# Vocabulary layer norm moved to VectorE and ScalarE, halves stored on arrival, attention spread, keys ahead of the second remainder

## The diff under test

GpSimd keeps only the zeroing of the vocabulary's row 0. VectorE makes the two sums of the layer norm, as one reduction each, at three places of the plan. ScalarE centres and scales the rows, 35 activations each. The raw halves are stored once they are there, the normalized ones when they are done. The attention's beats reach until 55 instead of 75 units before the plan's end. After the sort the keys are handled between the first and the second remainder, ScalarE copies the codes ahead of the third piece, and VectorE waits for the third piece after the mending instead of before it.

```diff
-        plan.append((42.0, "vocabulary", 0))
+        plan += [(17.0, "vocabulary sum", 0), (33.0, "vocabulary squares", 0), (38.5, "vocabulary", 0)]
         BEAT0 = 75.0
-        BEAT = (t - 75.0 - BEAT0) / (PAIRS + 1)
+        BEAT = (t - 55.0 - BEAT0) / (PAIRS + 1)
...
-            sp.wait_ge(vocab_done, 1)
-            for n in range(2):
-                for m in range(2):
+            for m in range(2):
+                if m == 0:
+                    sp.wait_ge(vocab_zero, 1)
+                    sp.wait_ge(vocab_rest, 16)
+                else:
+                    sp.wait_ge(vocab_done, 1)
+                for n in range(2):
                     half, to = slice(m * D, (m + 1) * D), slice((m ^ n) * D, ((m ^ n) + 1) * D)
...
-            def sum_rows(of, to):
-                zeroed.step(pool.tensor_tensor(vtree, of[:, :, 0:D // 2], of[:, :, D // 2:D], ALU.add))
-                for d in (16, 8, 4, 2):
-                    zeroed.step(pool.tensor_tensor(vtree[:, :, 0:d], vtree[:, :, 0:d], vtree[:, :, d:2 * d], ALU.add))
-                return pool.tensor_tensor(to, vtree[:, :, 0], vtree[:, :, 1], ALU.add)
-
-            pool.wait_ge(vocab_in, 16)
-            pool.wait_ge(vocab_rest, 16)
-            zeroed.step(pool.memset(vrow[0:1, 0, 0:D], 0.0))
-            zeroed.step(sum_rows(vrow[:, :, 0:D], vsum[:, 0, :]))
-            zeroed.step(pool.tensor_scalar(vsum[:, 1, :], vsum[:, 0, :], -1.0 / D, None, ALU.mult))
-            pool.tensor_tensor(vrow[:, :, D:2 * D], vrow[:, :, 0:D],
-                               vsum[:, 1, :].unsqueeze(2).broadcast_to([P, VB + 1, D]), ALU.add).then_inc(vocab_mid, 1)
...
-            pool.wait_ge(vocab_sq, 1)
-            sum_rows(vsq, vsum[:, 2, :]).then_inc(vocab_var, 1)
+            pool.wait_ge(vocab_in, 16)
+            pool.memset(vrow[0:1, 0, 0:D], 0.0).then_inc(vocab_zero, 1)
...
-            pool.wait_ge(vocab_rstd, 1)
-            pool.tensor_tensor(vrow[:, :, D:2 * D], vrow[:, :, D:2 * D],
-                               vsum[:, 3, :].unsqueeze(2).broadcast_to([P, VB + 1, D]), ALU.mult).then_inc(vocab_done, 1)
...
             act.wait_ge(vocab_mid, 1)
+            for n in range(VB + 1):
+                m = act.activation(vrow[:, n, D:2 * D], vrow[:, n, 0:D], ACT.Identity, bias=vsum[:, 1, n:n + 1])
+            m.then_inc(vocab_centred, 1)
+            act.wait_ge(vocab_centred, 1)
             act.activation(vsq[:, :, :], vrow[:, :, D:2 * D], ACT.Square).then_inc(vocab_sq, 1)
...
+            act.wait_ge(vocab_rstd, 1)
+            for n in range(VB + 1):
+                m = act.activation(vrow[:, n, D:2 * D], vrow[:, n, D:2 * D], ACT.Copy, scale=vsum[:, 3, n:n + 1])
+            m.then_inc(vocab_done, 1)
...
             act.wait_ge(table_back, 16)
-            for k in range(PIECES):
-                if k >= 1:
-                    act.wait_ge(rest_ready, k)
+            bf16_piece(0)
+            act.wait_ge(rest_ready, 1)
+            bf16_piece(1)
...
             act.activation(code_own[:, 4 * P:OWN * P], ps_att[0][:, 0:P], ACT.Copy).then_inc(code_kept, 1)
+            act.wait_ge(rest_ready, 2)
+            bf16_piece(2)
...
+                if what == "vocabulary sum":
+                    dve.wait_ge(vocab_zero, 1)
+                    dve.wait_ge(vocab_rest, 16)
+                    V.tensor_reduce(vsum[:, 0, :], vrow[:, :, 0:D], AX.X, ALU.add).then_inc(vocab_summed, 1)
+                    dve.wait_ge(vocab_summed, 1)
+                    V.tensor_scalar(vsum[:, 1, :], vsum[:, 0, :], -1.0 / D, None, ALU.mult).then_inc(vocab_mid, 1)
+                if what == "vocabulary squares":
+                    dve.wait_ge(vocab_sq, 1)
+                    V.tensor_reduce(vsum[:, 2, :], vsq, AX.X, ALU.add).then_inc(vocab_var, 1)
...
-            for k in range(2):
+            def take_off(k):
                 dve.wait_ge(piece_ready, k + 1)
...
+            take_off(0)
...
             pre.mark(V.tensor_copy(low_code[:, :, :], by_batch))
+            take_off(1)
             dve.wait_ge(gidx_ready, 2)
             pre.step(V.tensor_scalar(srt_s, srt_s, 2 * EDGE - 1, EDGE, ALU.bitwise_and, ALU.bitwise_xor))
...
-            dve.wait_ge(piece_ready, PIECES)
             mending.step(V.tensor_scalar(first_self, srt_s, float(FLAG), float(LANE), ALU.is_lt, ALU.mult))
...
+            dve.wait_ge(piece_ready, PIECES)
             pre.step(V.tensor_scalar(digit_i, edge_dst, 7, None, ALU.logical_shift_right))
```

More of the change, by code:

```diff
@@ L143, in build @@
         vsq = big[:, 4608:4608 + (VB + 1) * D].rearrange("p (j f) -> p j f", f=D)
-        vtree = big[:, 6912:6912 + (VB + 1) * D // 2].rearrange("p (j f) -> p j f", f=D // 2)
         y_ring = big[:, :].rearrange("p (s k f) -> p s k f", s=2, k=16)
@@ L292, in build @@
         vocab_mid = sem("vocab_mid")
+        vocab_zero = sem("vocab_zero")
+        vocab_summed = sem("vocab_summed")
+        vocab_centred = sem("vocab_centred")
         vocab_sq = sem("vocab_sq")
@@ L943, in _, with bf16_piece @@
                     act.activation(std[:, :], mv[:, :, 1], ACT.Sqrt, bias=eps[:, 0:1]).then_inc(std_ready, 1)
-            act.wait_ge(table_back, 16)
-            for k in range(PIECES):
-                if k >= 1:
-                    act.wait_ge(rest_ready, k)
+            def bf16_piece(k):
                 for h in range(HD):
@@ L951, in _ @@
                 m.then_inc(piece_ready, 1)
+            act.wait_ge(table_back, 16)
+            bf16_piece(0)
+            act.wait_ge(rest_ready, 1)
+            bf16_piece(1)
             act.wait_ge(ffn_in, 16 * 3)
@@ L1199, in _ @@
             dve.wait_ge(keys_in[1], 16)
+            dve.wait_ge(rest_ready, 1)
             own = srt_s.rearrange("p (i c) -> p i c", c=CH)[:, :, 0:OWN]
```

## The program it belongs to

```python
h = where(x != 0, W.T[x], 0)                        # 16384 tokens, 64 wide
n = layernorm(h)
h = h + sigmoid((n @ q_weight) @ n.T) @ n           # within each row of 256 tokens
n2 = layernorm(h)
hg = n2 @ W_gat                                     # 4 heads x 4 experts
e = leaky_relu(a_src[src] + a_dst[dst], 0.2)        # one per edge and head
alpha = segment softmax of e over dst
agg = segment_sum(hg[src] * alpha, dst) + b_gat
scores = mean over heads of layernorm(agg) * gamma + beta
w = softmax(top 2 of scores)
out = h + sum_e w_e * (gelu(n2 @ W1[e] + b1[e]) @ W2[e] + b2[e])
```

## Baseline

| what | value |
| --- | --- |
| time, median of 3 runs | 2844.52 us (2838.86 to 2844.96) |
| the profiled execution's own time | 2841.15 us |
| its span | 2839.4 us |
| VectorE busy, 150 to 200 us | 49.25 of 50 us |
| TensorE busy, 700 to 2500 us | 1742.47 of 1800 us |
| sum of 1280 elements a partition on VectorE (L1263), mean | 1420 ns |
| four normalizing activations of 128x64 on ScalarE (L922), in one merged row | 1.43 us |
| last store of the vocabulary's rows issued until | 83.80 us |
| node table back in SBUF, first piece copied by ScalarE | 516.76 to 525.70 us |
| last exchange of the sort | 584.53 to 587.02 us |
| remainder of a piece on VectorE (L1190); copy of a piece on ScalarE (L950) | 3.85 us; 8.77 to 9.02 us |
| mending (L1216 to L1230); digits (L1232 to L1235) on VectorE | 613.18 to 620.42; 620.34 to 625.23 us |
| first one-hots of the loop (L1241) | 626.67 us |

### Profiler output for the unedited kernel

How to read it: one execution, slowest core, us unless ns; L and a number is a source line. 1 busy time by engine, 2 the same in 40 slices (tenths; PEclk the granted TensorE clock), 3 DMA queues, 4 the chain that set the end, 5 groups by cost and what they waited for, 6 DMA issues and landing times. The chain is left out here.

```text
span 2839.4 us, 53985 instructions
## 1 busy us (share of the span) xinstructions
PE 2232.1 (79%) x19601; PEld 1926.0 (68%) x19601; DVE 2382.5 (84%) x5888; ACT 917.6 (32%) x1685; POOL 1867.0 (66%) x1876
## 2 busy tenths in 40 slices
PE   0566767119999999999999999999999999998000
PEld 0355555118888888888888888888888888887000
DVE  9899999977888888888888888888888888887476
ACT  0355555132322323322232323222222322232254
POOL 6543331047777777777777777777777777777574
PEclk9957766559999999999999999999999999999555
DMA  2211110111222222222222222222222222221343
GB/s 77 71 27 25 28 24 17 33 59 43 65 51 54 62 55 53 58 59 53 53 64 51 54 58 58 51 54 59 58 51 54 61 55 54 58 59 36 110 120 94
DMA packets 185642, 158.36 MB, mean 56 GB/s; under 512 B 87184, under 2 KB 164416, under 8 KB 184032
## 3 DMA queue, kind: packets, MB, share of 16 engines
q1 hardware_dynamic: 109600, 115.42, 13.5%
q0 software_dynamic: 58464, 35.81, 8.5%
q10 hardware_dynamic: 17392, 4.35, 0.7%
HBM read 99.57 MB, written 55.87 MB: 55 GB/s over the span
## 5 line engine op out<-in xcount | busy, mean ns | idle before, releaser
L698 POOL DMA_INDIRECT key_b<-node_table,src_i x1568 | 1538.2, 981 | 478.1 <-issue 478.1
L815 PE MATMUL ps_sort<-piece,work 128*128 128x256 bf16 x12288 | 1408.0, 273 | 14.9 <-DVE work L1241 14.9
L815 PEld LDWEIGHTS ps_sort<-piece,work 128*128 128x128 bf16 x12288 | 1190.7, 98 | 190.9 <-issue 57.8
L981 ACT ACTIVATE ex<-expo 128x136 f32<-128x136 f32 x128 | 40.5, 316 | 1242.9 <-DVE expo L1320 1242.9
L1340 DVE TENSOR_TENSOR shared<-iota,shared 128x1024 bf16<-128x1024 bf16 x512 | 319.6, 682 | 0.0
L676 POOL DMA_INDIRECT shared<-vocabulary_rows,ids x128 | 152.9, 1194 | 236.6 <-DVE X L1155 185.1
L815 PE MATMUL ps_att<-piece,work 128*128 128x256 bf16 x2304 | 267.0, 273 | 0.0
L1241 DVE TENSOR_SCALAR work<-near_code 128x640 bf16<-128x640 bf16 (+1 forms) x1024 | 255.3, 321 | 0.0
L1258 DVE TENSOR_TENSOR shared<-ps_sort,low_mask 128x512 f32<-128x512 f32 x256 | 165.0, 686 | 101.3 <-PE ps_att L815 77.6
L815 PEld LDWEIGHTS ps_att<-piece,work 128*128 128x128 bf16 x2304 | 224.0, 98 | 25.5
L1094 DVE TENSOR_TENSOR key_b<-key_a 128x1024 f32<-128x1024 f32 (+1 forms) x176 | 197.6, 1168 | 1.5
(11 more groups left out here) (259 smaller groups left out, 2565.9 us busy)
## 6 DMA issues: line engine op xcount, KB each, us to landing
spare<-row_codes SPq DMA_DIRECT2D x96, 320.0 KB
slot_rows<-orow SPq DMA_DIRECT2D x128, 204.0 KB, 2.0
key_b<-node_table,src_i POOLq DMA_INDIRECT x1568
expert_rows<-y_out SPq DMA_DIRECT2D x64, 256.0 KB
big<-expert_rows SPq DMA_DIRECT2D x8, 2048.0 KB, 7.9
spare<-row_codes SPq DMA_DIRECT2D x32, 256.0 KB
vocabulary_rows<-big SPq DMA_DIRECT2D x4, 1088.0 KB
result<-shared ACTq DMA_DIRECT2D x8, 512.0 KB, 9.7
```

The lines of the kernel that those rows point to most:

```text
L698: pool.indirect_dma_start(grow[:, i % GROW, c, :], None, table, bass.IndirectOffsetOnAxis(ap=gidx[:, i * CH + c:i * CH + c + 1], axis=0)). ...
L815: m = pe.matmul(ps_own[s][:, c, :] if c < 4 else ps_fifth[s], onehot[:, s, l, c * P:(c + 1) * P], piece[:, k, l, :, :].rearrange("p f l -> ...
```

## Measured

Faster: a run takes 0.96% less time than it did.

| what | before | after |
| --- | --- | --- |
| median | 2841.69 us (2838.47 to 2844.96, 4 runs) | 2814.43 us (2813.05 to 2816.04, 4 runs) |
| the profiled execution's own time | 2841.15 us | 2813.44 us |
| its span | 2839.4 us | 2811.7 us |
| ratio, 95% interval | | 0.9904 [0.9887, 0.9921] |

The change makes the kernel faster by 27.3 us, 1.0%.

A forecast was written before the change was run, and what follows sets the result against it. The prediction took the span as one chain, set by VectorE through the sort and TensorE in the loop; 13 (front) + 1 (spreading) + 7 (after the sort) = 21 us, 2844.5 to 2823.5, predicted as 2824 us, range 2815 to 2833.

The forecast's parts named there:

- Contention: Ahead of the first attention sum: GpSimd's layer norm costs VectorE some 14 us, which the change removes.
- The two sums on VectorE: Vocabulary layer norm: two sums of 2240 elements, about 2.5 us each, 5.3 us with waits, added to VectorE.
- ScalarE's rounds: Vocabulary layer norm: two rounds of 35 activations, some 12 us each, bring the normalized half at about 60 us.
- The wait that should have stayed: First attention sum: rows ready near 93.5 us, VectorE there near 89, so 4 us of wait left.
- the spreading of the attention: During the sort: attention ends some 20 us later, still 30 us ahead of the sort's end; gain 1 us.
- After the sort: Between sort and loop: remainder and copy chain stays, keys and mending slip beneath; first one-hots near 619.3, gain 7 us.
- the front's 13: Ahead of the first attention sum: gather near 73 instead of 86.46 us, sum near 93.5 instead of 106.79; gain 13 us.
- The way to slower: Slowing that isn't GpSimd's stays, sums add 5.3 us, later attention eats the rest by new waits: 2850 us; chance slower 0.02.

## Afterwards

### Why the prediction was right in its mechanism and short in its size

**Main cause.** The gain of 27.3 us is for two thirds the front, the work on the vocabulary ahead of the attention: with the vocabulary part alone the kernel took 2824.34 us against 2843.51, 19 us less. There the layer norm on GpSimd held two things up. It slowed VectorE's exchanges, 85.3 us of them ahead of the first attention sum (VectorE's first instruction on the gathered rows) where the same ones now take 69.3; and it ended late, with four stores behind it, so that the attention's first gather started at 86.46 us instead of 67.50. Of these 19 us, 10.4 are the early store of the raw halves: without it the gather starts at 77.92. The rest is the earlier end of the layer norm, and the faster exchanges have a part in that too, as VectorE's reciprocal, on which the scaling waits, stands among them: it starts at 45.72 us instead of 55.53, though ScalarE then takes 8.46 us for the scaling where GpSimd took 4.79. No run takes this part to pieces. From the kernel before, the reciprocal and the first store:

```profile
55.53 0.37 DVE L1152 RECIPROCAL vsum<-vsum 128x35 f32<-128x35 f32 x1
...
62.92 0.60 SPq L521 DMA_DIRECT2D vocabulary_rows<-big  x1
```

Both had to go: with the raw halves stored late again, the first sum waits 10.9 us and the kernel takes 2827.91 us; with twelve GpSimd products that nobody needs beside the exchanges, it takes 2839.67.

**Contention: right, slightly low.** The forecast scaled up from an exchange that took 6.04 us beside a product of 4.79, and put what GpSimd cost VectorE at some 14 us. It was 16. (Its 2.46 us for an exchange alone is slightly high: 2.36 with nothing beside it.) The two sums on VectorE were put at 5.3 us with their waits, and took 2.47 + 2.48 + 0.53 us. The mechanism shows by itself in the run with the added products: exchanges of 2.36 us took 6.48 beside them. The Trainium skill (SBUF — State Buffer, "Who interferes with whom") states that an instruction of VectorE with two inputs in SBUF contends with one of GpSimd that reads SBUF, not with one that only writes it. The traces agree: in the kernel before, two instructions of an exchange that began at 50.72 us took 1.29 us with a memset of GpSimd (50.79 to 51.10) beside them, as they do alone, and in the kernel with the added products the pair at 25.30 us took 1.29 too, beside a memset of 1.15 us. The sum, which has one input, took 2.47 us beside an added product and 2.48 without.

**ScalarE's rounds: the step that failed.** The layer norm on ScalarE is two rounds of 35 activations, one that centres and one that scales. The forecast took "some 12 us each", which is about the pace of the one row of four normalizing activations in 1.43 us, and so had the normalized half at about 60 us, the gather near 73 and the first sum near 93.5. A round took 8.47 us, 0.24 us per activation instead of 0.33; the half was there at 54.6 us, the gather started at 67.50 and the rows' products for the first sum ended at 85.9. Only the second round counts: ScalarE sat idle for 7.19 us between the two, until VectorE's sum of the squares (38.52 to 41.00 us), so by estimate a first round of 12 us would have cost nothing. Of the 5.4 us by which the half came sooner than forecast, the second round is 3.5; the forecast has no term for the other 1.9. From the gather to the products' end it took 18.4 us, 1.9 less than in the kernel before (86.46 to 106.75).

The row of four was the wrong one to scale: its activations take a scale and a bias from SBUF, one element per partition each, and those of the change take one of the two. One such activation alone lasts 439 ns with both and 331 with one. The Trainium skill (ScalarE: Activation LUTs, "What ACT_TABLE_LOAD costs") gives 186 ns and 0.833 ns per element for an activation with neither, 93 ns more for each such operand, and an overlap of 93 ns between activations in a row. An estimate from that page for 64 elements is 425 and 332 ns alone, and 0.33 and 0.24 us from one to the next. The traces agree in the spacing; the activation with both is 14 ns longer.

**The wait that should have stayed.** The forecast had the rows at 93.5 us and VectorE near 89, so 4 us of wait at the first sum. There is none. The products end at 85.9 us, and VectorE comes from its exchange at 86.85: now it is the last. The front's gain at the first sum was 19.9 us, not 13. Of the 6.7 us between the forecast's 93.5 and the 86.85, 4.5 are the wait that the late rows should have left, and 2.2 are VectorE, there 11.3 us earlier than before instead of some 9.

**Part of it is given back.** With the vocabulary part alone, the 20.0 us gained at the first sum are 17.8 at the sort's end: VectorE meets 2.3 us more of small waits in the attention than before (11.0 + 1.9 + 1.1 us, against 10.8 + 0.9). The forecast gave the spreading of the attention over a longer stretch of the sort 1 us. It takes such waits away: without it the changed kernel waits 14.4 us between 110 us and the sort's end, with it 12.2, and the last exchange starts 2.2 us earlier. The attention's end stays far from the sort's: the node table's first piece is copied from 513.82 us with the spreading and from 499.49 without, and the last exchange starts at 564.73. The forecast had it 20 us later and 30 us ahead; it was 14 and 51.

**After the sort: right, 1 us high.** The forecast kept the chain of remainder, copy, remainder, copy (VectorE takes a bfloat16 piece off the node table, ScalarE copies the next) and let the keys and the mending slip under it, for 7 us. The loop's first one-hots came 36.1 us behind the last exchange instead of 42.1: 6 us. The chain did stretch, by 1.3 us. The keys are loaded from DRAM, VectorE waits 2.5 and 2.9 us for their two parts, and with that the work on them ends at 581.70, after ScalarE's piece, whose copy ended at 580.42. The third copy (to 594.50) then bounds the digits, and the mending is hidden whole:

```profile
571.53 8.89 ACT L944 ACTIVATE piece<-shared 128x512 bf16<-128x512 f32 x4 [48.75 <-DVE shared L1200]
...
581.70 3.83 DVE L1200 TENSOR_TENSOR shared<-shared,piece 128x512 f32<-128x512 f32 x4
...
585.56 8.94 ACT L944 ACTIVATE piece<-shared 128x512 bf16<-128x512 f32 x4 [4.27 <-DVE shared L1200]
...
594.54 1.23 DVE L1246 TENSOR_SCALAR work<-shared 128x2048 int32<-128x2048 int32 x1 [0.52 <-ACT piece L944]
...
600.87 4.26 DVE L1255 TENSOR_SCALAR work<-near_code 128x640 bf16<-128x640 bf16 x16
```

This is the timeline of the kernel after between the sort and the loop: the second copy, the second remainder, the third copy, the digits, the one-hots.

**The sum.** The forecast was 13 for the front, 1 for the spreading and 7 for the work after the sort, 21 us; the one-hots moved by 17.8 + 2.2 + 5.8 = 25.8. That this gain reaches the end, as the forecast held, the times bear out. The step that failed is the front's 13, and in it the rows that come late by ScalarE's 12 us a round: a round took 8.5, and the wait of 4 us was none. The way to slower (slowing that isn't GpSimd's stays) did not come about: with the products gone the exchanges of 1024 elements took 2.29 to 2.45 us.

### What to carry to other kernels

An engine off the critical path can hold up the one on it twice, by contention while it works and by the lateness of what it delivers; moving its work pays in full only when both go, so size both and take the later one at the place where they meet. When a duration is scaled from another row, match the operands (a scale and a bias from SBUF, or one of them) and not only the shape. Store what is there early, when the last store stands ahead of the first load.

### What the runs showed of the hardware

- VectorE and GpSimd went forward at one pace, as if they took turns instruction by instruction: with the added products, products began at 30.10, 33.36 and 36.62 us and VectorE's instructions at 31.14, 34.29 and 37.66. Twelve products of 1280 elements ran in 37.1 us beside twelve instructions of VectorE in 34.9 us, which alone take 12.0. The records of VectorE's instructions show no idle time there but longer instructions, 3.2 to 3.3 us where they take 1.2, so a busy engine in such a stretch isn't working all that time.
- GpSimd was held up too: copies of 64x8 elements took 1.07 us beside exchanges in the kernel before, and 0.18 and 0.19 us in the kernel after, beside VectorE's one-input sum.

The two timelines, before and then after:

```profile
48.32 2.36 DVE L1094 TENSOR_TENSOR key_a<-key_b 128x1024 f32<-128x1024 f32 x2
...
49.66 1.07 POOL L642 COPY wg_s<-wg_sum 64x8 f32<-64x8 f32 x1
```

```profile
18.91 2.47 DVE L1154 TENSOR_REDUCE vsum<-big 128x35 f32<-128x2240 f32 x1
19.10 0.18 POOL L634 COPY wg_s<-wg_sum 64x8 f32<-64x8 f32 x1
```
